# Transformer layer on 8 cores: twelve projection products moved from before the first head into the heads, with low parts and normalization scales on VectorE

### What does this kernel compute?

```python
x = x + attention(layernorm(x), Wq, bq, Wk, bk, Wv, bv, Wo, bo)   # 32 heads of 32, causal, D = 1024
x = x + ffn(layernorm(x), qweight, lut4, lut8, bias)
# layernorm: (x - mean) / sqrt(var + 1e-5)
# ffn: weights looked up by their 4-bit codes in lut4, y = x @ w.T + bias;
#      a token whose norm is over 64 takes 8-bit codes and lut8 instead
```

### What does the change do?

Four things change. `STEPS_FIRST` loses twelve products, so the loop of heads begins twelve products earlier and one slot more has projections. The low parts of all weight chunks but two go to VectorE. Of the normalization's scale only the power stays on GpSimd; the rest is done on VectorE, by other operations. And the ends are ordered anew: the homes, loads and splits of the output layer's chunks, the output products of the first token tile cut in halves and spread over slots 25 to 31, the order of splits and normalizations around the turn of x1, and the last output product behind the first turn.

```diff
 STEPS_SLOT = 2 * STEPS // GH
-STEPS_FIRST = 4 * STEPS + STEPS_SLOT
+STEPS_FIRST = 4 * STEPS
 SLOT_CHUNK = QK_CHUNK + 6
...
-    return V_CHUNK <= n < SLOT_CHUNK - 2 or n >= WO_CHUNK + RING + 2 or n > V_CHUNK and n % 2 == 1
+    return n not in (0, SLOT_CHUNK - 2)
...
         xT_pairs = [xT_hi[:, 2 * i:2 * i + 2, :].rearrange("p k t -> p (k t)") for i in range(4)]
-        w_hi += [w_parts[:, 0], xT_pairs[0], xT_pairs[2], w_stack[:, 0]]
-        w_lo += [w_parts[:, 1], xT_pairs[1], xT_pairs[3], w_stack[:, 1]]
+        w_hi += [xT_pairs[0], xT_pairs[2], w_parts[:, 0], w_stack[:, 0]]
+        w_lo += [xT_pairs[1], xT_pairs[3], w_parts[:, 1], w_stack[:, 1]]
         row_max = [sb(f"row_max{i}", [P, OWN]) for i in range(2)]
...
         stats_done = sem("stats_done")
+        sum_done = sem("sum_done")
+        power_done = sem("power_done")
         rstd_chain = sem("rstd_chain")
-        rstd_done = sem("rstd_done")
         xn_done = sem("xn_done")
...
                     load_w(n)
-                if s % 2 == 0 and WO_CHUNK + 3 <= n < F_CHUNK + 1:
-                    load_w(n - 1)
+                if s % 2 == 0 and WO_CHUNK + 3 <= n:
+                    if n == WO_CHUNK + 3:
+                        load_w(n - 1)
+                    load_w(n)
                 for o in range(5, OTILES):
...
                     load_late((s - HEADS + 6) // 2)
-            load_w(F_CHUNK - 1)
             for t in range(OWN):
...
         def _(pool):
-            chain = [0]
-            def rstd(var, v):
-                def step(instruction):
-                    chain[0] += 1
-                    instruction.then_inc(rstd_chain, 1)
-                    pool.wait_ge(rstd_chain, chain[0])
-                step(pool.tensor_scalar(v[0], var, EPS, None, ALU.add))
-                step(pool.tensor_tensor(v[1], v[0], neg_half[0:var.shape[0], 0:var.shape[1]], ALU.pow))
-                step(pool.tensor_tensor(v[2], v[1], v[1], ALU.mult))
-                step(pool.tensor_tensor(v[2], v[2], v[0], ALU.mult))
-                step(pool.tensor_scalar(v[2], v[2], -0.5, 1.5, ALU.mult, ALU.add))
-                pool.tensor_tensor(v[3], v[1], v[2], ALU.mult).then_inc(rstd_done, 1)
+            def power(t, number):
+                pool.wait_ge(sum_done, number + 1)
+                pool.tensor_tensor(ln_rs[:, 1, t:t + 1], ln_rs[:, 0, t:t + 1], neg_half[:, 0:1], ALU.pow)\
+                    .then_inc(power_done, 1)
...
                                rows.unsqueeze(1).to_broadcast([ROWS - ROW_MASK, GH, QN + SEQ])).then_inc(rows_set, 16)
-            for t in range(TILES):
-                if t == OWN:
-                    pool.wait_ge(xn_done, OWN)
-                    split_lo(pool, 0)
-                pool.wait_ge(stats_done, t + 1)
-                rstd(ln_mv[:, t:t + 1, 1], [ln_rs[:, i, t:t + 1] for i in range(4)])
-            pool.wait_ge(xn_done, TILES)
-            split_lo(pool, 1)
+            power(0, 0)
+            power(1, 1)
+            pool.wait_ge(xn_done, OWN)
+            split_lo(pool, 0)
+            power(2, 2)
+            power(3, 3)
             pool.tensor_copy(identb[:, :], ident[:, :]).then_inc(consts, 1)
...
             for t in range(OWN):
-                pool.wait_ge(stats_done, TILES + t + 1)
-                rstd(ln_mv[:, t:t + 1, 1], [ln_rs[:, i, t:t + 1] for i in range(4)])
+                power(t, TILES + t)
             for t in range(OWN):
...
                     act.wait_ge(w_used, n - PAIRS_LATE + 1)
-                elif n == WO_CHUNK + RING:
+                elif n == WO_CHUNK + RING + 2:
...
                         act.wait_ge(stacked[pair], GROUPS * 6 * 16)
-                elif n in (WO_CHUNK + RING + 1, WO_CHUNK + RING + 2):
+                elif n in (WO_CHUNK + RING, WO_CHUNK + RING + 1):
...
-            split_hi(0)
             for t in range(TILES):
...
                     x_hi(t, half, banks[X_BANKS[t] + half])
-                if t == 1:
-                    split_hi(1)
+                if t < 2:
+                    split_hi(t)
             act.wait_ge(small_loaded, 16)
...
-            for n in range(F_CHUNK, F_CHUNK + 5):
+            for n in range(F_CHUNK, F_CHUNK + 3):
                 split_hi(n)
             x1_hi(0)
-            for n in range(F_CHUNK + 5, F_CHUNK + 7):
+            for n in range(F_CHUNK + 3, F_CHUNK + 7):
                 split_hi(n)
...
                 dve.bn_aggr(dst, ln_bn[:, :, :].rearrange("p a b -> p (a b)")).then_inc(stats_done, 1)
+            chain = [0]
+            def step(instruction):
+                chain[0] += 1
+                instruction.then_inc(rstd_chain, 1)
+                dve.wait_ge(rstd_chain, chain[0])
+            def halve(t, number):
+                dve.wait_ge(stats_done, number + 1)
+                dve.tensor_scalar(ln_rs[:, 0, t:t + 1], ln_mv[:, t, 1:2], EPS, None, ALU.add).then_inc(sum_done, 1)
+                step(dve.tensor_scalar(ln_rs[:, 2, t:t + 1], ln_mv[:, t, 1:2], EPS, -0.5, ALU.add, ALU.mult))
+            def rstd(t, number):
+                v = [ln_rs[:, i, t:t + 1] for i in range(4)]
+                dve.wait_ge(power_done, number + 1)
+                step(dve.tensor_scalar(v[0], v[2], v[1], v[1], ALU.mult, ALU.mult))
+                step(dve.tensor_scalar(v[3], v[0], 1.5, v[1], ALU.add, ALU.mult))
...
                 statistics(x_in[t], t, ln_mv[:, t, :])
+                halve(t, t)
             def x_normalize(t):
-                dve.wait_ge(rstd_done, t + 1)
+                rstd(t, t)
                 normalize(x_in[t], x_in[t], t)
...
             x_statistics(0)
+            x_normalize(0)
             x_statistics(1)
-            x_normalize(0)
             x_normalize(1)
...
             x_normalize(3)
+            split_lo(dve, 1)
             x_lows(2)
...
                 statistics(x1[t], TILES + t, ln_mv[:, t, :])
+                halve(t, TILES + t)
             def x1_normalize(t):
-                dve.wait_ge(rstd_done, TILES + t + 1)
+                rstd(t, TILES + t)
                 normalize(spans_last(x1n[t]), x1[t].rearrange("p (h s) -> p h s", s=SPAN), t)
...
             x1_statistics(0)
+            x1_normalize(0)
             split_lo(dve, F_CHUNK)
-            split_lo(dve, F_CHUNK + 1)
-            x1_normalize(0)
-            split_lo(dve, F_CHUNK + 2)
             x1_lo(0)
+            for n in range(F_CHUNK + 1, F_CHUNK + 5):
+                split_lo(dve, n)
             x1_statistics(1)
-            split_lo(dve, F_CHUNK + 3)
-            split_lo(dve, F_CHUNK + 4)
+            split_lo(dve, F_CHUNK + 5)
             x1_normalize(1)
-            split_lo(dve, F_CHUNK + 5)
             split_lo(dve, F_CHUNK + 6)
...
             pe.wait_ge(v_copied, 2 * TILES)
-            def token_layer(first_chunk, kt, t, hi_part, lo_part, done):
+            def token_layer(first_chunk, kt, t, hi_part, lo_part, done, halves=range(HALVES)):
...
                 tokens = slice(t * P, (t + 1) * P)
-                for half in range(HALVES):
+                for half in halves:
                     for part, (a, w) in enumerate(((hi_part, hi), (hi_part, lo), (lo_part, hi))):
...
-            early = {HEADS - 7: [(0, 0)], HEADS - 6: [(1, 0)], HEADS - 5: [(2, 0)], HEADS - 3: [(3, 0)],
-                     HEADS - 1: [(4, 0)], HEADS: [(0, 1)], HEADS + 1: [(5, 0), (1, 1)],
+            def output_half(kt, half):
+                pe.wait_ge(tr_free, turned("group", kt))
+                if kt == 0:
+                    pe.wait_ge(qk_lo_done, 2 * GROUPS)
+                token_layer(WO_CHUNK, kt, 0, attT_hi, attT_lo, None, (half,))
+            middle_half = {HEADS - 7: (0, 0), HEADS - 5: (1, 1), HEADS - 3: (3, 0), HEADS - 1: (4, 0)}
+            last_half = {HEADS - 7: (0, 1), HEADS - 6: (1, 0), HEADS - 5: (2, 0), HEADS - 4: (2, 1),
+                         HEADS - 3: (3, 1), HEADS - 1: (4, 1)}
+            early = {HEADS: [(0, 1)], HEADS + 1: [(5, 0), (1, 1)],
                      HEADS + 3: [(2, 1), (6, 0)], HEADS + 4: [(3, 1)]}
...
                     attend((s - 2) // 2)
+                if s in middle_half:
+                    output_half(*middle_half[s])
                 for f in fills[:1]:
...
                 steps = until
+                if s in last_half:
+                    output_half(*last_half[s])
                 if s < HEADS + 4:
...
                     fill(*use)
-            for kt in range(4, KT):
+            for kt in range(4, KT - 1):
                 output_step(kt, 1)
...
             turn_x1(0)
+            output_step(KT - 1, 1)
             pe.wait_ge(x_lo_done, 2 * (TILES + 1))
-            for kt in range(KT - 3):
+            for kt in range(KT - 2):
                 last_step(kt, 0)
             turn_x1(1)
-            last_step(KT - 3, 0)
             last_step(KT - 2, 0)
```

### What does the profiler show before the change?

One profiled execution on the slowest core, in us unless ns is written; L12 is line 12 of the kernel. 1 busy time (PEld: TensorE's weight loads), 2 busy tenths in 40 slices (PEclk: granted clock), 3 DMA queues, 4 the chain that ended last, 5 costly groups with the idle time before them and its releaser, 6 DMA issues.

```text
span 305.2 us, 4434 instructions; the slowest of 8 cores (299.9 to 305.2 us)
## 1 busy us (share of the span) xinstructions
PE 260.4 (85%) x1593; PEld 207.0 (68%) x1593; DVE 233.4 (76%) x300; ACT 158.2 (52%) x215; POOL 145.3 (48%) x170
## 2 busy tenths in 40 slices
PE   0486999999897899989998999896869878979992
PEld 0376887888786687867776878774646656757781
DVE  1568589989479988798799888969994769577621
ACT  1224643451863468854964787459435573281500
POOL 3656453660555664718185647372945480045100
PEclk9999999999999999999999999999787799999997
DMA  6889477202506427225356251623586034000832
GB/s 144 167 204 347 126 138 172 84 5 78 140 22 158 112 59 156 90 66 131 108 131 163 69 134 34 170 53 93 133 256 228 1 65 72 2 0 0 104 108 73
DMA packets 16826, 33.55 MB, mean 110 GB/s; under 512 B 7808, under 2 KB 7808, under 8 KB 16800
## 3 DMA queue, kind: packets, MB, share of 16 engines
q1 hardware_dynamic: 16064, 31.02, 39.3%
q0 software_dynamic: 736, 2.20, 4.9%
HBM read 22.72 MB, written 1.05 MB: 78 GB/s over the span
## 4 chain that ended last, share of the span: by engine, by line
PE 48%; DVE 15%; issue 9%; ACT 8%; POOL 8%; DMA 5%; SPq 5%; ACTq 0%; DVEq 0%; POOLq 0%
PE k_ps L1130 10%; SPq L452 5%; PE score_ps L1266 5%; PE score_ps L1227 4%; PE st_ps L1227 4%; DVE look L857 3%; PE q_ps L1130 3%; DMA ffn_w<-x 3%; PE q_ps L1266 2%; PE pv_ps L1179 2%; PE k_ps L1266 2%; PE st_ps L1162 2%; PE q_ps L1227 2%; PE pv_ps L1227 2%; PE tr_ps L1227 2%
## 5 line engine op out<-in xcount | busy, mean ns | idle before, releaser
L569 POOL TENSOR_SCALAR max_cols<-row_max 128x2 fp32r<-128x2 f32 x32 | 27.7, 864 | 65.0 <-DVE row_max L843 64.9
L556 POOL TENSOR_SCALAR look<-masks,lut_diff,lut 128x1024 f32<-128x1024 uint16 x23 | 41.7, 1815 | 31.1 <-DVE masks L879 23.8
L857 DVE COPY_PREDICATED ffn_w<-masks,look 128x1024 int32<-128x1024 uint16 x24 | 40.5, 1687 | 0.6
L857 DVE COPY_PREDICATED look<-masks,look 128x1024 int32<-128x1024 uint16 x24 | 33.3, 1386 | 4.6 <-POOL look L556 4.6
L690 ACT ACTIVATE look<-masks,lut,lut_diff 128x1024 f32<-128x1024 uint16 x22 | 27.3, 1239 | 9.2 <-DVE ffn_w L857 9.1
L766 ACT ACTIVATE probs<-st_ps 128x768 f32<-128x768 f32 x32 | 25.9, 811 | 11.0 <-PE st_ps L1165 10.6
L1130 PE MATMUL k_ps<-xT_hi,w_hi 128*128 128x512 f32 (+1 forms) x72 | 28.4, 395 | 1.3 <-POOL w_lo L405 1.3
L1130 PE MATMUL k_ps<-xT_hi,w_lo 128*128 128x512 f32 (+1 forms) x72 | 26.6, 370 | 0.0
L1130 PE MATMUL k_ps<-xT_lo,w_hi 128*128 128x512 f32 (+1 forms) x72 | 26.6, 369 | 0.0
L870 DVE TENSOR_TENSOR masks<-words,places 128x1024 uint16<-128x1024 uint16 x32 | 25.8, 821 | 0.0
L842 DVE TENSOR_REDUCE row_max<-score_ps 128x1 f32<-128x256 f32 x32 | 13.5, 422 | 15.3 <-PE score_ps L1151 15.3
(11 more groups left out here) (270 smaller groups left out, 722.6 us busy)
## 6 DMA issues: line engine op xcount, KB each, us to landing
stack<-qk_parts SPq DMA_DIRECT2D x96, 96.0 KB, 2.2
w_raw<-w_chunks SPq DMA_DIRECT2D x14, 512.0 KB, 6.1
early<-w_chunks SPq DMA_DIRECT2D x14, 512.0 KB, 6.6
ffn_w<-x SPq DMA_DIRECT2D x4, 512.0 KB, 5.2
late<-w_chunks SPq DMA_DIRECT2D x4, 512.0 KB, 5.2
late<-x SPq DMA_DIRECT2D x2, 512.0 KB, 9.0
late<-bo POOLq DMA_DIRECT2D x2, 512.0 KB, 5.8
late<-fbias POOLq DMA_DIRECT2D x2, 512.0 KB, 8.4
```

Of the source, the lines that this page charges most:

```text
L556: pool.tensor_scalar(look_buffer(o, LEAF_TO[j]).bitcast(F32), low_bit[:, :], lut_diff[:, o, j:j + 1], lut[:, o, 2 * j:2 * j + 1], ALU.mult ...
L569: pool.tensor_scalar(hi, row_max[par][:, :], -1.0, None, ALU.mult).then_inc(neg_max_hi, 1)
L857: dve.copy_predicated(dst, masks[plane][:, :], src).then_inc(dq_done, 1)
```

### What were the times without the change?

| | |
|---|---|
| time, median of 3 runs | 308.57 us (306.79 to 309.29) |
| profiled execution, time | 307.09 us |
| its span, slowest core (7) | 305.2 us |
| spans of the 8 cores | 299.9 to 305.2 us |
| TensorE busy | 260.4 us (85%) |
| VectorE busy | 233.4 us (76%) |
| ScalarE busy | 158.2 us (52%) |
| GpSimd busy | 145.3 us (48%) |
| chain that ended last | PE 48%, DVE 15%, issue 9%, ACT 8%, POOL 8%, DMA 5%, SPq 5% |

### What was predicted before the run?

It took a chain, not TensorE, to set the pace at the start, and saw TensorE idle gaps in late heads and at the end. Terms 2.5 + 3.5 - 1.5 + 2 = 6.5 us; forecast 302.0 us, between 297 and 308.

### Faster or slower?

New time over old: 1.016, so slower.

The changed kernel takes 312.82 us (median of 4 runs, 311.59 to 313.56) against 307.68 us before (306.18 to 309.29): a ratio of 1.016, 95% interval 1.009 to 1.023. It is slower by 5 us.

A forecast was written before the change was run, and what follows sets the result against it.

The forecast's parts named there:

- only move: Among the heads: the twelve products change place while TensorE's work stays the same; no term of the sum was given to it.
- The terms for the rest: Whole kernel: start, late heads, VectorE charge and end, 2.5 + 3.5 - 1.5 + 2 = 6.5 us earlier.
- The start: Before the heads: shorter scale steps, first K weights' low part on VectorE, tile 1's statistics waiting; 2.5 us earlier.
- The last heads and the ends of the output layer: 210 to 250 us: sooner weight load and half output products fill TensorE's idle gaps; 3.5 us gained.
- VectorE's new work: 90 to 210 us: six more splits, 7.3 us, on VectorE, while GpSimd loses as many; charged 1.5 us.
- the worst case: 90 to 210 us: VectorE, 93% busy, delays row maxima; 7.3 us lost without the 3.5, 311.4 us; slower given 0.08.
- The end: Last stretch, two scale chains: shorter chains and an output product behind the first turn cover 2 us of TensorE's 2.6 idle.

### Why was the prediction wrong?

The prediction was 302.0 us, 297 to 308; the kernel took 312.82 us, against 307.68 before. The step that failed is the sentence that the twelve products "only move" among the heads, which puts the move at nothing in the sum. It counted TensorE's work, which indeed is the same (1593 products), and not what the move does to the order and the waits of the engines.

- **Main cause: the move of the twelve products.** With them put back in front and everything else of the change kept, the kernel took 299.57 us instead of 312.82: the move costs 13.2 us, and that is more than the rest of the change earns (8.1 us, from 307.70 before). The terms for the rest had a sum of 6.5 us, so with the products in front the kernel is 2.4 us faster than the forecast.
- **Half of it is one order on SyncE, the engine that issues the transfers.** A group's stack is the set of twelve transfers that lay out its queries and keys for the score products. The move makes each group's keys one head later, which puts the sixth group's stack behind a weight load that waits for its buffer until VectorE is done with it at 180.84 us. The stack goes out at 181.30 us; with only the stack issued ahead of the load it goes out at 176.96, and in the kernel before at 171.44. TensorE waits 2.13 us for it at head 20 and 3.00 us for the query parts held up behind it; with the stack first the one wait is gone and the other is 1.38 us. From head 19 to 24 TensorE idles 4.9 us instead of 1.1 (medians of the cores), and its granted clock is 0.94 to 0.95 on all eight cores, where it is 1.00 before and with the stack first. With only the stack issued ahead of the load, the changed kernel took 306.17 us, 6.6 us less. With the stack put behind the load and nothing else changed, the kernel before took 315.38 us, 7.7 us more than 307.70.
- **The other 6.6 us (306.17 to 299.57) are placed, but their causes stay open in part.** Between the kernel with the stack first and the one with the twelve products back in front lie 0.9 us from head 0 to 4, 2.8 from head 4 to 19, 1.1 from head 19 to 24 and 1.9 from head 24 to 31, by medians of the cores. In the first four heads the twelve products, 1.5 us of TensorE, no longer stand between the first scores of heads 0 and 1. TensorE then waits 4.1 us for the row maxima on every core, and 1.9 with the products in front. The stretch is longer only where the clock fell: with the stack first it takes 25.1 to 25.3 us on five cores, at a granted clock of 0.93, and 23.7 on three cores, at 1.00, as long as with the products in front. Further on TensorE waits for the low part of the queries ahead of a query projection; its waits on core 2 with the stack first, from 79 to 250 us (total, times, longest):

```profile
PE q_ps L1140 <- DVE qk_parts L841: 3.3, 3, 1.4
```

  With the twelve products back in front that wait doesn't occur. That it is a cause of the loss was not tested alone. One candidate was: the first half of an output product, ahead of which TensorE waited about 2 us, put at the end of its slot changed nothing (306.29 against 306.17 us).
- **The start, forecast 2.5 us: right.** The scale's steps moved off GpSimd and the first low part off it too, and the first head's scores start 2.2 us sooner (79.0 against 81.2 us).
- **The last heads and the ends of the output layer, forecast 3.5 us: near in the changed kernel, too small for what they can do.** From head 24 to 31 it gained 3.0 us, and with the twelve products in front 5.2 us (36.2 to 31.0). ScalarE's wait for the late weight load, 4.8 us on core 2 before, is gone from the waits of the changed kernel's core 2.
- **VectorE's new work, charged 1.5 us, and 7.3 us in the worst case: neither came.** With the low parts of eight chunks back on GpSimd the kernel was no faster (313.33 against 312.82 us), and with VectorE's new work kept and the products in front it took 299.57. The worst case, in which a busier VectorE delays the row maxima, named the wrong engine: its time, 311.4 us, came near the measured one by luck. The split costs 1.21 us on VectorE and 2.38 on GpSimd here. The Trainium skill, "GPSIMD Engine Reference", section "Engine selection", calls GpSimd about twice as slow for elementwise work with two inputs; this trace's factor of 1.97 agrees. In this kernel the exchange among the heads changed the time by no more than the noise.
- **The end, forecast 2 us: it gave nothing.** From head 31 to the end takes 62.4 us against 61.7, and 62.0 with the products in front. From 270 to 285 us TensorE is idle for 0.7 us where it was 2.6, as the change was to do, but other waits took their place. TensorE's waits on core 2 from 262 us on, the longest in the kernel before and those in the changed kernel (total, times, longest):

```profile
PE q_ps L1266 <- DVE x1T L1019: 1.6, 1, 1.6
```

```profile
PE q_ps L1276 <- DVE w_stack L406: 1.6, 1, 1.6
PE tr_ps L1217 <- ACT ffn_w L686: 0.7, 1, 0.7
PE q_ps L1276 <- DVE x1T L1031: 0.2, 1, 0.2
```

  The wait for x1's low part, 1.6 us before, is 0.2 us, and 1.6 us for a weight chunk's low part is new: VectorE makes it behind the second tile's statistics.

### What carries over to other kernels?

When work is moved across an iteration of a software pipeline, list what its end releases on *every* engine's program order, the one that issues transfers above all. In this kernel a stack that was ready stood 4.3 us behind an earlier load that still waited for its buffer, and on an engine that shows no busy time this is seen only in its own timeline. Ask also what the moved work stood in front of: it may have covered a wait. Where a change has parts that earn and one that costs, run it without each part: here one line decides between 299.57 and 312.82 us.

### What did the runs show of the hardware that was not expected?

Short waits of TensorE near the first heads were followed by its lower clock, on some cores and not on others. In the changed kernel TensorE waits for the row maxima three times, 4.1 us in all, between the first scores of heads 0 and 4, on every core. On six cores the granted clock of this stretch is 0.93, and it takes 25.0 to 25.3 us; on the other two, with the same waits, it is 1.00, and it takes 23.7 us. So there the lower clock cost 1.3 to 1.6 us on top of the waits. In the kernel before, where the waits in this stretch are 1.9 us, it is 1.00 on all eight cores.

On the changed kernel's slowest core the waits are 0.85, 1.23 and 2.01 us, ahead of the transposes of the first three heads; then the granted clock fell. The timeline of TensorE there (start us, us, what, idle time before it in brackets):

```profile
85.16 0.40 PE L1140 MATMUL k_ps<-xT_hi,w_lo 128*128 128x512 f32 x1
85.40 0.40 PE L1140 MATMUL k_ps<-xT_hi,w_hi 128*128 128x512 f32 x1
...
98.00 0.57 PE L1202 MATMUL tr_ps<-identr,max_cols 128*100 128x128 f32 x2 [2.01 <-POOL max_cols L564]
98.37 0.73 PE L1140 MATMUL k_ps<-xT_hi,w_hi 128*128 128x512 f32 x1
98.90 0.63 PE L1140 MATMUL k_ps<-xT_lo,w_hi 128*128 128x512 f32 x1
99.33 0.63 PE L1140 MATMUL k_ps<-xT_hi,w_lo 128*128 128x512 f32 x1
```

Windows of the same core (us, busy PE, PEld, DVE, ACT, POOL, clock, DMA share, GB/s):

```profile
92.00:97.00 5.00, 3.61 (x28) 3.10 (x28) 4.96 (x8) 1.68 (x3) 1.86 (x3) 1.00 0.68 159
98.00:100.00 2.00, 2.00 (x6) 1.71 (x7) 2.00 (x2) 1.37 (x2) 0.00 (x0) 0.50 0.87 346
102.00:107.00 5.00, 5.00 (x38) 4.15 (x35) 3.21 (x5) 2.75 (x5) 2.06 (x3) 1.00 0.20 76
```

From 98 to 100 us the granted clock is 0.50, the lower of the two levels (1.2 of 2.4 GHz), and the same products start 0.43 us apart instead of 0.24; from 102 to 107 us it is 1.00 again.
